# A transformer layer on eight cores: all TensorE work between head and tail in 64-row tiles

### What does this kernel compute?

```python
x = x + attn_a(layernorm(x))   # 16 heads of 64, softmax(q k^T / 8) v, biases, head mask
x = x + ffn(layernorm(x))      # x @ base_w.T + base_b, plus a top-2-of-8 router over rank-16 LoRA
x = x + attn_b(layernorm(x))   # 16 heads of 64, no biases, own weights
x = x + ffn(layernorm(x))      # the same ffn weights
```

### What does the change do?

Between head and tail every matmul is of a 64-row tile. A filler job of K = 128 becomes a low half ("lo", rows 0 to 63) and then a high half ("hi", rows 64 to 127), each with all pieces of the job and the full number of columns, into the same bank; hi waits on a semaphore for the end of lo, and meanwhile the next job's lo may run. Filler has three banks in place of two. The products of both halves go to one bank in turns: at each change of the half, TensorE waits for the other half's products. VectorE's add of the two halves falls away. Scores are issued step by step, and the turn of two steps is gone: the model fills each step's slot piece by piece, on whichever tile is free. Constants of the model are new too.

```diff
-SIGNAL, SWITCH, EXP = 100, 100, 1010
+SIGNAL, SWITCH, EXP = 100, 100, 1012
...
-TURNS = (2, 2, 2, 2)
-PROJ_END = 62
+PROJ_END = 52
+FULL_OUT, ROW_OUT, BACK = 300, 313, 144
+SCORE, PV = 110, 31
+LATE = 120
+HAND = 340
+OVER = 330
+QUICK = ("ax", "bound")
 
 AHEAD = 2
 PAIR = 8 * 8 * 216 + 4 * 32 * 56 + 60
-PACE = (415, 510, 590, 590)
-MOST = (600, 850, 850, 850)
+PACE = (380, 480, 530, 560)
+MOST = (750, 750, 750, 750)
...
+    def lo_piece(self):
+
+        kind, at, c, by = self.lo
+        if c == 0:
+            self.give_bank(kind, at, by)
+        t = self.on_tile(0, COST[kind])
+        self.order.append(("lo", (kind, at, c)))
+        self.spent += COST[kind]
+        if kind in ("q", "k", "v", "bound"):
+            self.made += COST[kind]
+        self.lo[2] = c + 1
+        if c + 1 == PIECES[kind]:
+            self.add("half", kind, at)
+            self.lo_end[(kind,) + at] = t
+            self.half.append((kind, at, 0, by))
+            self.lo = None
...
+    def hi_piece(self):
+
+        kind, at, c, by = self.hi
+        self.clock["tensor"] = max(self.clock["tensor"], self.hi_from())
+        t = self.on_tile(1, COST[kind])
+        self.order.append(("hi", (kind, at, c)))
+        self.hi[2] = c + 1
+        if c + 1 == PIECES[kind]:
+            self.made_whole(kind, at, by, t + ROW_OUT)
+            self.hi = None
...
     def score(self, n):
-        self.add("score", n)
-        t = max(self.clock["tensor"], self.done.get(("exp", n - 2), 0) + SIGNAL)
-        if not self.rowtiled:
-            t += SWITCH
-        self.rowtiled = True
-        self.clock["tensor"] = t + 216
-        self.clock["scalar"] = max(self.clock["scalar"], t + 216 + SIGNAL) + EXP
-        self.done[("exp", n)] = self.clock["scalar"]
-
-    def pv(self, n):
-        self.add("pv", n)
-        t = max(self.clock["tensor"], self.done[("exp", n)] + SIGNAL)
-        if n % 8 == 0 and n:
-            t = max(t, self.done[("sum", n // 8 - 1)] + SIGNAL)
-        if not self.rowtiled:
-            t += SWITCH
-            self.rowtiled = True
-        self.clock["tensor"] = t + 255
-        if n % 64 == 63:
-            self.done[("pair", n // 64)] = self.clock["tensor"]
-        if n % 8 == 7:
-            b = n // 8
+
+        t = max(self.clock["tensor"], self.done.get(("exp", n - 2), 0) + BACK)
+        self.clock["tensor"] = t
+        left = [0, 0]
+        while min(left) < 2:
+            r = 0 if left[1] == 2 or left[0] < 2 and max(self.tile_free[0], t) <= max(self.tile_free[1], t) else 1
+            self.on_tile(r, SCORE)
+            self.order.append(("score", (n, r, left[r], sum(left) == 3)))
+            left[r] += 1
+        self.add("exp", n)
+        start = max(self.clock["scalar"], max(self.tile_free) + ROW_OUT)
+        self.clock["scalar"] = start + EXP
+        self.done[("exp", n)] = start + 1112
...
+    def pv_from(self, r):
+
+        if self.part[r]:
+            return 0
+        m, other = self.ahead[r], self.ahead[1 - r]
+        b = min(self.ahead) // 8
+        if m // 8 != b or self.part[1 - r] or ("exp", m) not in self.done:
+            return None
+        if m - other >= 2 or self.side == 1 - r and m > other:
+            return None
+        t = self.done[("exp", m)] + BACK
+        if m == other and m % 8 == 0:
+            return max(t, self.done[("sum", b - 1)] + BACK) if b else t
+        return t if self.side == r else max(t, self.side_end + HAND)
...
+    def slot(self, n, target, proj, proj_target):
+
+        until = self.done[("exp", n - 1)] + BACK if n else 0
         self.place_small()
         self.place_proj_small(proj)
-        while self.spent < target:
-            if not self.begun:
-                now = self.clock["tensor"]
+        while True:
+            self.settle(proj)
+            now = self.clock["tensor"]
+            at = [max(f, now) for f in self.tile_free]
+
+            def more(r, kind):
+                return at[r] + COST[kind] <= until + (OVER if self.spent < target else LATE)
+
+            pv = [w and (self.part[r] > 0 or at[r] + 8 * PV <= until + LATE or min(self.ahead) <= n - 3)
+                  for r, w in enumerate(self.wants_pv(at))]
+            lo = not pv[0] and (more(0, self.lo[0]) if self.lo else len(self.half) < 2 and more(0, "q")
+                                and self.next_lo(proj, proj_target))
+            t = self.hi_from()
+            hi = not pv[1] and t is not None and t <= at[1] and (more(1, self.hi[0]) or pv[0] and at[1] <= at[0])
+            can = [pv[0] or lo, pv[1] or hi]
+            if not any(can):
+                t = self.next_pv()
+                if t is not None and (max(t, min(at)) + 8 * PV <= until + LATE or min(self.ahead) <= n - 4):
+                    self.clock["tensor"] = max(now, t, min(at) + 1)
+                    continue
+                return
+            r = 1 if not can[0] or can[1] and at[1] < at[0] else 0
+            if pv[r]:
+                self.pv_piece(r)
+            elif r == 0:
+                self.lo_piece()
+            else:
+                self.hi_piece()
...
+    s.banks = (0, 1, 6)
+    s.tile_free = [s.clock["tensor"] + SWITCH] * 2
...
-            for many in TURNS * 8:
+            for i in range(64):
...
-                first = (8 * p + h) * 64 + i
-
-                s.score(first)
-                i += many
-                if p == 0 and (64 * h + i) % 20 == 0 and tiles:
+                n = (8 * p + h) * 64 + i
+                s.score(n)
...
-                s.fill(target, proj, made)
-                s.score(first + 1)
-                for n in range(first - 2, first):
-                    if n >= 0:
-                        s.pv(n)
+                    made = max(made, PAIR * (8 + AHEAD) * (64 * h + i + 1) / 512)
+                s.slot(n, target, proj, made)
...
+                s.drain_row(near, keep=keep)
...
-    psF = [ctx.enter_context(nc.psum_tensor(n, [128, 512], F32)) for n in ("psF0", "psF1")]
+    psF = [ctx.enter_context(nc.psum_tensor(n, [128, 512], F32)) for n in ("psF0", "psF1", "psF2")]
     psS = [ctx.enter_context(nc.psum_tensor(n, [128, 1024], F32)) for n in ("psA", "psB")]
-    psO = ctx.enter_context(nc.psum_tensor("psO", [128, 1024], F32))
+    psO = ctx.enter_context(nc.psum_tensor("psO", [128, 512], F32))
     bank = [psF[0][:, :], psF[1][:, :], psS[0][:, 0:512], psS[0][:, 512:1024], psS[1][:, 0:512],
-            psS[1][:, 512:1024], psO[:, 0:512], psO[:, 512:1024]]
+            psS[1][:, 512:1024], psF[2][:, :], psO[:, :]]
...
-                ps = psS[n % 2]
                 c = 8 * p + h
                 qb, qo, qs = place_of("q", c)
                 kb, ko, ks = place_of("k", c)
-                for kt in range(2):
-                    for r in range(2):
-                        out = ps[:, r * 512 + kt * 256:r * 512 + (kt + 1) * 256]
-                        keys = kb[64 * r:64 * r + 64, ko + (2 * k + kt) * ks:ko + (2 * k + kt) * ks + 128]
-                        if qs == 128:
-                            queries = qb[64 * r:64 * r + 64, qo + g * 256:qo + (g + 1) * 256]
-                        else:
-                            queries = tok[0][64 * r:64 * r + 64, 2 * g * 1024:(2 * g + 2) * 1024].rearrange(
-                                "p (t j) -> p t j", t=2)[:, :, qo:qo + 128]
-                            out = out.rearrange("p (t j) -> p t j", t=2)
-                        mm = q.matmul(out, keys, queries, start=True, stop=True, tile_position=(64 * r, 0))
-                mm.then_inc(score_rdy, 1)
+                out = psS[n % 2][:, r * 512 + kt * 256:r * 512 + (kt + 1) * 256]
+                keys = kb[64 * r:64 * r + 64, ko + (2 * k + kt) * ks:ko + (2 * k + kt) * ks + 128]
+                if qs == 128:
+                    queries = qb[64 * r:64 * r + 64, qo + g * 256:qo + (g + 1) * 256]
+                else:
+                    queries = tok[0][64 * r:64 * r + 64, 2 * g * 1024:(2 * g + 2) * 1024].rearrange(
+                        "p (t j) -> p t j", t=2)[:, :, qo:qo + 128]
+                    out = out.rearrange("p (t j) -> p t j", t=2)
+                mm = q.matmul(out, keys, queries, start=True, stop=True, tile_position=(64 * r, 0))
+                if whole:
+                    mm.then_inc(score_rdy, 1)
             elif name == "pv":
-                (n,) = at
+                n, r, i = at
                 p, h, g, k = step_at(n)
-                w.wait_ge(exp_done, n + 1)
-                evicted(jobs[("v", p, h, k // 2)])
-                if n == 0:
-                    evicted(sch.head[6])
-                    evicted(sch.head[7])
-                if k == 0:
-
-                    w.wait_ge(o_out, n // 8)
-                p0 = (n % EXPS) * 1024
-
-                for kt in range(2):
-                    vb, v0 = v_at(8 * p + h, 2 * k + kt)
-                    for a in range(4):
-                        hh, j = a // 2, a % 2
-                        o = p0 + hh * 512 + kt * 256 + j * 128
```

(257 more changed lines are left out.)

119 lines of the change are left out of this document (83 added, 36 removed).

### Where does the old version spend its time?

The page is one execution under the profiler, slowest core; times in us unless marked ns, Lnnn a source line. Parts: engine busy times, 40 slices in busy tenths (PEclk is TensorE's granted clock), DMA queues, the critical chain, the costliest instruction groups (busy, mean ns, idle before and its releaser), DMA issues.

```text
span 2558.7 us, 118554 instructions; the slowest of 8 cores (2532.7 to 2558.7 us)
## 1 busy us (share of the span) xinstructions
PE 2429.6 (95%) x49968; PEld 1492.1 (58%) x49968; DVE 1432.8 (56%) x3307; ACT 2205.6 (86%) x2164; POOL 429.2 (17%) x518
## 2 busy tenths in 40 slices
PE   5999999999999999998999999999899999999897
PEld 3656666656555556665655666656566665666443
DVE  6455655444666565554566666555355555554475
ACT  6999999989999889998889898988788899899731
POOL 3000011001132221101121221211111111112233
PEclk9999999999999999999999999999899999999899
DMA  7232232133252523122232333222522222223544
GB/s 173 48 56 54 52 61 35 25 73 61 46 102 68 90 60 53 49 37 60 32 82 53 74 74 69 63 52 45 93 66 49 50 65 64 63 38 107 134 105 113
DMA packets 238730, 172.33 MB, mean 67 GB/s; under 512 B 203520, under 2 KB 203520, under 8 KB 238208
## 3 DMA queue, kind: packets, MB, share of 16 engines
q0 software_dynamic: 38800, 108.04, 16.6%
q1 hardware_dynamic: 198544, 56.69, 14.8%
q10 hardware_dynamic: 864, 0.03, 0.0%
HBM read 115.44 MB, written 33.55 MB: 58 GB/s over the span
## 4 chain that ended last, share of the span: by engine, by line
PE 85%; ACT 7%; issue 3%; DMA 2%; DVE 1%; DVEq 1%; POOL 0%; ACTq 0%; SPq 0%; POOLq 0%
PE psO L954 18%; PE psF L990 17%; PE psB L933 12%; PE psF L986 9%; PE psA L933 9%; PE psF L1016 8%; PE psF L1033 7%; ACT s_pbuf L1250 6%; PE psF L1025 1%; PE psF L1039 1%; DMA s_wow<-wo_b 1%; DMA s_tok<-x 1%; DMA s_aoT<-s_tok 1%; PE psA L1033 0%; PE psO L1016 0%
## 5 line engine op out<-in xcount | busy, mean ns | idle before, releaser
L1250 ACT ACTIVATE s_pbuf<-psB,s_negb 128x1024 bf16<-128x1024 f32 x1024 | 1141.3, 1115 | 205.0 <-PE psB L933 168.4
L1250 ACT ACTIVATE s_pbuf<-psA,s_negb 128x1024 bf16<-128x1024 f32 x1024 | 1136.2, 1110 | 28.0 <-PE psA L933 22.7
L954 PE MATMUL psO<-s_vaug,s_pbuf 64*128 64x65 bf16 x26624 | 561.5, 191 | 15.1 <-issue 13.3
L954 PEld LDWEIGHTS psO<-s_vaug,s_pbuf 64*128 64x128 bf16 x26624 | 535.7, 95 | 37.7 <-issue 19.2
L990 PE MATMUL psF<-s_tok,s_wset 128*128 128x512 bf16 x1992 | 514.0, 383 | 2.2 <-ACT s_tok L1279 1.2
L933 PE MATMUL psB<-s_qt,s_kt 64*128 64x256 bf16 x3328 | 329.7, 276 | 33.8 <-ACT s_pbuf L1250 33.1
L933 PE MATMUL psA<-s_qt,s_kt 64*128 64x256 bf16 x3328 | 324.0, 272 | 15.9 <-issue 6.4
L990 PEld LDWEIGHTS psF<-s_tok,s_wset 128*128 128x128 bf16 x1992 | 163.2, 98 | 226.1 <-issue 91.0
L933 PEld LDWEIGHTS psB<-s_qt,s_kt 64*128 64x128 bf16 x3328 | 98.4, 94 | 316.6 <-issue 298.3
L986 PE MATMUL psF<-s_wset,s_tok 128*128 128x128 bf16 x4032 | 270.5, 220 | 2.0 <-issue 2.0
L1128 DVE COPY s_osum<-psO 128x260 f32<-128x260 f32 x256 | 109.7, 429 | 283.2 <-PE psO L954 280.0
(11 more groups left out here) (218 smaller groups left out, 2257.0 us busy)
## 6 DMA issues: line engine op xcount, KB each, us to landing
s_xr<-x POOLq DMA_DIRECT2D x48, 512.0 KB, 5.3
mid<-s_xr POOLq DMA_DIRECT2D x32, 512.0 KB, 3.5
s_tok<-x SPq DMA_DIRECT2D x16, 512.0 KB, 19.1
s_xr<-mid POOLq DMA_DIRECT2D x16, 512.0 KB, 4.0
y<-s_xr POOLq DMA_DIRECT2D x16, 512.0 KB, 3.2
s_tok<-mid POOLq DMA_DIRECT2D x16, 512.0 KB, 6.3
y<-s_tok POOLq DMA_DIRECT2D x16, 512.0 KB, 3.8
s_wset<-wq_a POOLq DMA_DIRECT2D x16, 256.0 KB, 4.8
```

The costliest lines, as they stand in the source:

```text
L954: mm = q.matmul(psO[:, r * 512 + a * 65:r * 512 + (a + 1) * 65], pbuf[64 * r:64 * r + 64, o:o + 128], vb[64 * r:64 * r + 64, v0 + hh * 65: ...
L1250: q.activation(pbuf[:, (n % EXPS) * 1024:(n % EXPS + 1) * 1024], psS[n % 2][:, :], AF.Exp, bias=negb[:, c % 8:c % 8 + 1], scale=0.125).the ...
```

### How long did it take before?

| | |
|---|---|
| time, median of 3 executions | 2554.37 us (2553.87 to 2568.78) |
| the profiled execution's own time, span of the slowest core (core 5) | 2558.7 us |
| spans of the 8 cores in it | 2532.7 to 2558.7 us |
| mean granted TensorE clock of the cores | 0.986 to 0.993 |
| TensorE matmuls busy | 2429.6 us (95%), 49968 matmuls |
| ScalarE busy | 2205.6 us (86%) |
| VectorE busy | 1432.8 us (56%) |
| GpSimd busy | 429.2 us (17%) |
| chain that ended last | TensorE 85%, ScalarE 7%, issue 3%, DMA 2% |

### What was expected?

TensorE was taken to bound the steps: 512 x 1.025 + 1536 x 1.075 is 2176 us, with head 61 and tail 115 2352 us, plus 28 us for drains and jitter: 2380 us, range 2300 to 2490.

### What happened to the run time?

The kernel now needs 9.0% more time.

The kernel became slower: 2789.19 us (2784.56 to 2831.65) against 2554.37 us, ratio 1.0897 with a 95% interval of 1.0866 to 1.0928. The forecast was 2380 us. The longest execution, 2831.65 us, ran with a lower granted clock on one die (0.93) and is not in the ratio.

The account below looks back on a forecast made before the run.

Parts of the forecast that it names:

- TensorE bounds the steps: Later stages: TensorE slices 97 to 98% busy hold the pace; ScalarE alone would need 2068 us, some 310 us less.
- switching between the row-tiled and the full-array form costs 0.095 us a step: Empty gaps between scores and filler, 0.08 and 0.11 us; all-64-row work removes both, 195 us in 2048 steps.
- the 1.075 us that was forecast: Time per step forecast for 1536 of the 2048 steps, after the lightly filled first quarter.
- TensorE then needs 1.03 to 1.06 us per step: TensorE per step after the change: 0.23 us score, 0.25 products, 0.55 to 0.58 filler.
- near 1.02: Step time in us in the first, lightly filled quarter, where ScalarE's pitch bounds it; 1.025 in the sum.
- Staggering, turns between halves and their waits cost 0.02 to 0.03 us a step: Estimated loss from staggered halves, products alternating through one bank with semaphore waits, and no half lacking a partner.
- Head and tail don't change, and 28 us cover the drains: Head stays 61 us, tail 115 us; 28 us added for pass-end drains and jitter the plan can't follow.
- The way to the other side that was named: In-order TensorE waits stop both tiles; 0.11 us a step beyond the gain gives some 2590 us; slower by over 1%: 0.12.

### Why was the prediction wrong?

The largest cause of the slowdown is that TensorE ran out of instructions. The change cuts each filler matmul into two, so TensorE has 57907 matmuls and as many weight loads instead of 49968 of each, and wants to run them in less time. Its program comes in 16 KB transfers, 256 instructions or about 124 matmuls each. Before, TensorE stopped 22 times at the edge of such a block, 21 us together; after, 176 times, 175 us (core 6). In the kernel after I made half as many product matmuls of twice the width, with the same columns and the same order, which leaves out half of the queries' products. The time fell from 2789.19 to 2611.54 us, and the stops from 175 to 28 us. The same edit took only 43 us off the kernel before. So about 135 us of the time hang on the number of instructions. The second cause is nearly as large: the drain at the end of the third pass and the tail grew by 132 us. What the 64-row form gained in the steps pays for part of both: the steps lost 94 us, though the stops alone grew by 154.

- **TensorE bounds the steps, and switching between the row-tiled and the full-array form costs 0.095 us a step.** The gaps were there, and they went: at a change from scores to filler or products the next start of TensorE came up to 0.20 us later before, and within 0.06 us in nine changes of ten after. With five exp buffers and the wide products the steps take 1.08 to 1.09 us instead of 1.14 in the kernel before with the same wide products. So a gain of 0.05 to 0.06 us a step is shown. With the narrow products that the change has, no run came near the 1.075 us that was forecast.
- **TensorE then needs 1.03 to 1.06 us per step.** This is the step that failed. It added up durations from the kernel before and left out what each instruction costs in supply. In 1200 to 1500 us the kernel before ran 6141 matmuls in about 262 steps, 23.4 a step; after, 6905 in 256, 27.0 a step. A block of 124 matmuls lasted 5.3 steps, 6.1 us at 1.15 us a step; at the hoped-for 1.075 us it would have lasted 4.6 steps, 4.9 us. In the trace of the kernel after, a transfer starts 2.3 us after TensorE entered a block, takes 1.0 us, and TensorE can go on 1.4 us after it (all medians), which makes 4.7 us (estimate from these three). Against this the mean block of the forecast left almost nothing, and blocks with many short matmuls lasted 3 to 4 us: those under 4 us hold 51 filler matmuls of 128 columns and 2 of 512 on average, those of 5 to 6 us 16 and 9. In place of 1.075 us the steps took 1.18 to 1.23 us. The first pass, "near 1.02" in the forecast, took 1.23 us a step and has 59 of the 175 us of stops.
- **Staggering, turns between halves and their waits cost 0.02 to 0.03 us a step.** Not the main loss, but one wait was missed: the plan doesn't foresee that an exp must wait until the products of four steps before have left its buffer. ScalarE waited 154 us so, 9 before. A fifth buffer took these waits away and gave only 21 us (2768.43 us), since the stops for instructions grew from 175 to 221 us; together with the wide products it gave 55 us. Forcing the products one step earlier made the kernel slower still, 2912.66 us.
- **Head and tail don't change, and 28 us cover the drains.** Mis-sized by 108 us. The plan leaves filler over, so 87 us of drain without an exp stand at the end of the third pass (4 before), 22 us of them a wait of TensorE for a transpose, and the tail takes 164 us (115 before). With more filler put into the steps, drain and tail shrank by 106 us and the steps grew by 45, so by the total 61 us of it could be won by placing; the stops fell by 43 us in the same run, so the share of placing may be smaller.
- **The way to the other side that was named**, in-order waits for the other half, had the right direction, but its time (2590 us) was too low and its cause another: the long stops have no semaphore in front of them.
- **The granted clock** was not in the forecast. TensorE ran 201 us at 1.2 GHz instead of 46 (core 6). In the steps alone it was 140 us instead of 34, and 37 us with the wide products, so most of it went with the stops. Another 48 us lie in the drain, where TensorE was busy 51 of 88 us, and they stay with the wide products. What the lower clock cost in time was not separated.

The Trainium skill (Runtime: NRT & Kernel Launch, Instruction fetch mechanics) says that the program is streamed in 16 KiB blocks of 256 instructions, fetched by the sequencer while it runs the current one, at a cost that is "mostly hidden". The block size agrees with this trace (123 or 124 matmuls with their loads between stops); that the cost is hidden doesn't, by 175 us on core 6.

### What carries over to other kernels?

Before cutting matmuls into smaller tiles, count instructions per microsecond, not only columns: weight loads count too. Here 84 of 109 blocks of 256 instructions that were used up in under 4 us were followed by a stop, 44 of 103 that lasted 4 to 5 us, and 41 of 212 that lasted 5 to 6 us. Look for "issue" idles without a semaphore that fall on the same place of every 256 instructions, and test the suspicion by making some matmuls wider at equal columns, on both kernels. When a plan made ahead promises a faster step, look also at what it leaves for drain and tail, and check that every ring of buffers is in the plan.

### What did the runs show of the hardware that was not expected?

TensorE restarts about 1.4 us (median 1.41 us on core 6, nine in ten between 1.2 and 1.6) after the end of an instruction transfer that itself takes 0.9 to 1.4 us. The transfer for the next block starts 2.3 us (median) after TensorE entered the present one, 1.5 to 3.8 us in four blocks of five (359.10 to 361.06 us, 368.37 to 372.20 us). Why it starts so late was not tried; the transfer at 372.20 us began just after a burst of transposes on the DMA queues.

The two halves of the array don't start in program order. On core 5, at half clock, the third product matmul of step 296 started on rows 0 to 63 at 434.09 us, while a filler matmul for rows 64 to 127 that stands ahead of it in the program started at 434.40 us. The Trainium skill (TensorE: Matmul & The Clock Gate, The mechanism) says that matmuls start strictly in program order; across two row tiles this trace differs by 0.31 us. So here a half that had work queued did not hold back the other one; what a semaphore wait for one half does to the other, this stretch doesn't show.
